# A decoder layer on one core: b2 added to the expert tiles' results by VectorE, an earlier weight split, fewer loads per tile and per batch, and another order of calls

### Which function is being tuned?

```python
# x [16,256,128] f32; ctx [16,64,128]; mask [16,256,64]
x = x + self_attention(layernorm(x), Wq, Wk, Wv, Wout)              # 16 heads of 8
x = x + cross_attention(layernorm(x), ctx, mask, Wq, bq, ..., bo)   # 16 heads of 64
# mixture of experts: 8 experts, the 2 best for each token
h = layernorm(x).reshape(-1, 128)
top_v, top_i = top_k(h @ w_router.T, 2)
weights = softmax(top_v)
for e in range(8):
    h1 = gelu(h @ w1[e].T + b1[e])                                  # 512 wide, erf form
    mixed += weights_of(e) * (h1 @ w2[e].T + b2[e])
x = x + mixed
```

### What was edited?

- b2 was added by two matmuls for each tile, with ones as weights and b2 in three bf16 pieces. These matmuls, the pieces, their DRAM tensor and their load for each tile are gone. b2 now lies repeated over the 128 partitions in the array of w2, and the copy of `down`'s result out of PSUM, done by ScalarE before, is now an addition of b2 done by VectorE.
- After the loop, VectorE splits w1 and the turned rows of tile t + 1 in the turn in which it split those of tile t before.
- One register per tile holds expert and place together (the table has one row in place of two, made in 14 steps in place of 13).
- The rows sent back lie in the order of the tokens, with both results of a token beside each other, and a batch is fetched in one DMA, not two.
- In the last six batches GpSimd weighs the first results, ScalarE the second ones, and VectorE adds each with one instruction per 256 columns.
- On every engine the calls in a pass of the loop stand in another order, and the place at which the pass is cut is another one.

```diff
-    w2_late = [w2_t[(LATE + n) % NW] for n in range(NW)] + [r[:, 0:FB * D + FB] for r in late]
-    b2_late = [b2p[(LATE + n) % NW][:, :] for n in range(NW)]
-    b2_late += [r[0:NPIECE, FB * D + FB:FB * D + FB + D // 2].bitcast(BF16) for r in late]
+    w2_late = [w2_t[(LATE + n) % NW] for n in range(NW)] + [r[:, 0:W2] for r in late]
...
             for m in range(TN // P):
-                eng.matmul(ps[:, m * D:(m + 1) * D], ones_b[0:NPIECE, :], b2_of(t), start=True, stop=False)
                 for f in range(FB):
                     last = eng.matmul(ps[:, m * D:(m + 1) * D], hidden[t % 2][:, f, m * P:(m + 1) * P],
-                                      w2_of(t)[:, f * D:(f + 1) * D], start=False, stop=(f == FB - 1))
+                                      w2_of(t)[:, f * D:(f + 1) * D], start=(f == 0), stop=(f == FB - 1))
             last.then_inc(sem["down"], 1)
...
@@ TensorE, one pass of the loop over batches (part) @@
-            times_v(a - 1, 7)
-            max_scores(a, 6)
-            values(a)
             turn_o(bb)
             turn_s(t[0])
             turn_s(t[1])
             max_scores(a, 7)
+            turn_attn(bb)
+            if j == -4:
+                fold(0, fxk, fxq)
+                fold(1, fxk, fxq)
+            warm(bb, "turn_x2")
...
             max_scores(a + 1, 5)
+            times_v(a, 7)
+            max_scores(a + 1, 6)
+            values(a + 1)
...
@@ ScalarE @@
-        def keep_y(t):
-            if t is None:
-                return
-            ac.wait_ge(*stored(t % NY, t))
-            ac.wait_ge("down", t + 1)
-            eng.activation(y[t % NY][:, :, :].rearrange("p m d -> p (m d)"), small.at("down", t)[:, 0:TN // P * D],
-                           ACT.Copy).then_inc(sem["y"], 1)
+        def weigh_second(b):
+            ac.wait_ge("gate_2", b + 1)
+            ac.wait_ge(f"y_in_{b % 4}", 16 * (b // 4 + 1))
+            for m in range(ST):
+                last = eng.activation(yb[b][:, 1, m, :], yb[b][:, 1, m, :], ACT.Copy, scale=gates[:, b, 1, m:m + 1])
+            last.then_inc(sem["weighed_1"], 1)
...
@@ VectorE @@
+        def add_weighed(b):
+            for k in range(2):
+                ve.wait_ge(f"weighed_{k}", b + 1 - FIRST[-1])
+                if k:
+                    ve.wait_ge("combine_0", b + 1)
+                eng.tensor_tensor(x3_all[:, b, :, :], x3_all[:, b, :, :], yb[b][:, k, :, :], ALU.add).then_inc(
+                    sem["combine" if k else "combine_0"], 1)
+
+        def keep_y(t):
+            if t is None:
+                return
+            ve.wait_ge(*loaded_in(t))
+            ve.wait_ge(*stored(t % NY, t))
+            ve.wait_ge("down", t + 1)
+            eng.tensor_tensor(y[t % NY][:, :, :], small.at("down", t)[:, 0:TN].rearrange("p (m d) -> p m d", d=D),
+                              w2_of(t)[:, FB * D:FB * D + D].unsqueeze(1).to_broadcast([P, TN // P, D]),
+                              ALU.add).then_inc(sem["y"], 1)
...
-            ve.wait_ge(f"y_in_{b % 4}", 32 * (b // 4 + 1))
+            ve.wait_ge(f"y_in_{b % 4}", 16 * (b // 4 + 1))
...
-        for t in range(sum(BESIDE.values()), len(TILES)):
-            split_s(t)
-            split_late(t)
-            place_rows(t)
+            max_keep(a + 1, 5)
+            max_keep(a + 1, 6)
+            normalise(bb + 1)
+        split_late(LATE)
+        split_s(LATE)
+        place_rows(LATE)
+        for t in range(LATE, len(TILES)):
+            if t > LATE + 1:
+                keep_y(t - 2)
+            if t + 1 < len(TILES):
+                split_late(t + 1)
+                split_s(t + 1)
+                place_rows(t + 1)
             if t in COMBINED_LATE:
                 combine(COMBINED_LATE[t])
+        keep_y(len(TILES) - 2)
+        keep_y(len(TILES) - 1)
         for b in range(FIRST[-1], NB):
-            combine(b)
+            add_weighed(b)
...
@@ GpSimd @@
+        def weigh_first(b):
+            po.wait_ge("gate_2", b + 1)
+            po.wait_ge(f"y_in_{b % 4}", 16 * (b // 4 + 1))
+            eng.tensor_tensor(yb[b][:, 0, :, :], yb[b][:, 0, :, :],
+                              gates[:, b, 0, :].unsqueeze(2).to_broadcast([P, ST, D]), ALU.mult).then_inc(
+                sem["weighed_0"], 1)
...
@@ SyncE @@
             if t < LATE + NW:
-                sp.wait_ge("down", t + 1 - NW)
+                sp.wait_ge("y", t + 1 - NW)
                 sp.wait_ge("place", t + 1 - NW)
             if t >= LATE:
                 sp.wait_ge("pv", 8 * NB)
                 sp.wait_ge("turn_o", 2 * NB)
-                sp.wait_ge("down", t + 1 - NL)
+                sp.wait_ge("y", t + 1 - NL)
                 sp.wait_ge("place", t + 1 - NL)
             event = loaded_in(t)[0]
-            x_at = eng.value_load(table[g][0:1, 1, i:i + 1], min_val=0, max_val=NE * STRIDE[g] // TN)
-            eng.dma_start(xs_of(t)[:, :, :], xs_dram[g][bass.ds(x_at * TN, TN), :].rearrange(
+            at = eng.value_load(table[g][0:1, i:i + 1], min_val=0, max_val=(NE * STRIDE[g] // TN + 1) * NE - 1)
+            expert = at % NE
+            eng.dma_start(xs_of(t)[:, :, :], xs_dram[g][bass.ds(at // NE * TN, TN), :].rearrange(
                 "(n p) d -> p n d", p=P)).then_inc(sem[event], 16)
-            expert = eng.value_load(table[g][0:1, 0, i:i + 1], min_val=0, max_val=NE - 1)
             if t < LATE:
                 eng.dma_start(f32(w1_t[t % NW]), w1_dram[bass.ds(expert * P, P), :]).then_inc(sem[event], 16)
             else:
                 eng.dma_start(w1_late[(t - LATE) % NL], w1.rearrange("e p f -> (e p) f")[bass.ds(expert * P, P), :]).then_inc(
                     sem[event], 16)
             eng.dma_start(w2_of(t), w2[bass.ds(expert * P, P), :]).then_inc(sem[event], 16)
-            eng.dma_start(b2_of(t), b2_dram[bass.ds(expert * NPIECE, NPIECE), :]).then_inc(sem[event], 16)
...
             if b >= 4:
-                sp.wait_ge(f"y_in_{b % 4}", 32 * (b // 4))
-            for k in range(2):
-                at = k * NT_ALL + b * S
-                eng.dma_start(yb[b][:, k, :, :], y_dram[at:at + S, :].rearrange("(m p) d -> p m d", p=P)).then_inc(
-                    sem[f"y_in_{b % 4}"], 16)
+                sp.wait_ge(f"y_in_{b % 4}", 16 * (b // 4))
+            eng.dma_start(yb[b].rearrange("p k m d -> p (k m) d"),
+                          y_dram[b * 2 * S:(b + 1) * 2 * S, :].rearrange("(p n) d -> p n d", p=P)).then_inc(
+                sem[f"y_in_{b % 4}"], 16)
```

More of the change, by code:

```diff
@@ L50 @@
 NY = 8
+W2 = FB * D + D + FB
 WARM = {"turn_x2": {j: 8 for j in range(5, 11)}, "rank": {j: 8 for j in range(0, 5)}, "turn_p": {j: 8 for j in range(0, 11)}}
@@ L220, in program @@
     skipped, x_at_f = sb("skipped", [P, TMAX]), sb("x_at_f", [P, TMAX])
-    table = [sb(f"table_{g}", [1, 2, NT[g]], I32) for g in range(len(GROUPS))]
+    table = [sb(f"table_{g}", [1, NT[g]], I32) for g in range(len(GROUPS))]
+    expert_at = sb("expert_at", [1, TMAX])
     zero_at = [sb(f"zero_at_{g}", [1, NE], I32) for g in range(len(GROUPS))]
@@ L226, in program @@
     nothing = sb("nothing", [P, TN // P, DW])
-    b2p = [sb(f"b2p_{n}", [NPIECE, D], BF16) for n in range(NW)]
-    setup_or_hidden, ctx_r = sb("setup_or_hidden", [P, 4 * 1024 + 16]), sb("ctx_r", [P, 2 * NB * T2], F32R)
+    setup_or_hidden, ctx_r = sb("setup_or_hidden", [P, 2 * FB * TN + NW * W2]), sb("ctx_r", [P, 2 * NB * T2], F32R)
     taken = 0
@@ L240, in program @@
     hidden = [part_of(setup_or_hidden, FB * TN).rearrange("p (f s) -> p f s", f=FB) for n in range(2)]
-    w2_t = [part_of(setup_or_hidden, FB * D + FB) for n in range(NW)]
+    w2_t = [part_of(setup_or_hidden, W2) for n in range(NW)]
     taken = 0
@@ L619, in route @@
                 return
-            pe.wait_ge("bo_wr_b2", 48)
+            pe.wait_ge("bo_wr", 32)
             pe.wait_ge("x3t", b + 1)
@@ L667, in tensor_program @@
             max_scores(a, 7)
+            turn_attn(bb)
[3 more added lines that the diff above has]
+            warm(bb, "turn_x2")
             up(t[0])
-            if j == -4:
-                vectors()
-            turn_attn(bb)
+            turn_s(t[2])
+            turn_x3(d - 1)
             for n in UNITS.get(j, ())[0:1]:
@@ L678, in tensor_program @@
                     value_side(n)
-            turn_x3(d - 1)
+            up(t[1])
+            if j == -4:
+                vectors()
             project(bb)
-            turn_s(t[2])
-            up(t[1])
             turn_max(a)
+            route(c)
             turn_s(t[3])
-            route(c)
             turn_x(l)
+            up(t[2])
+            down(t[0])
             for n in UNITS.get(j, ())[1:2]:
@@ L689, in tensor_program @@
                 value_side(n)
-            up(t[2])
-            down(t[0])
-            warm(bb, "turn_x2")
+            warm(bb, "turn_p")
             rank(c)
-            up(t[3])
             turn_x2(bb)
             max_scores(a + 1, 0)
-            warm(bb, "turn_p")
             down(t[1])
             turn_p(d, 0)
```

(126 more changed lines are left out.)

113 lines of the change are left out of this document (38 added, 75 removed).

### Where does the old version spend its time?

The page is one execution under the profiler, slowest core; times in us unless marked ns, Lnnn a source line. Parts: engine busy times, 40 slices in busy tenths (PEclk is TensorE's granted clock), DMA queues, the critical chain, the costliest instruction groups (busy, mean ns, idle before and its releaser), DMA issues.

```text
span 819.7 us, 16915 instructions
## 1 busy us (share of the span) xinstructions
PE 702.5 (86%) x5793; PEld 511.1 (62%) x5793; DVE 551.5 (67%) x1253; ACT 428.2 (52%) x798; POOL 475.4 (58%) x616
## 2 busy tenths in 40 slices
PE   3686789999999998988988888989898886999991
PEld 2562546657666575565655656575757775998881
DVE  8563878888888888888788882847444624446543
ACT  1135556665665745646636464666666442555450
POOL 1202245686686776966856653756567675764441
PEclk9676989999999988989989798999999997999996
DMA  4474774847757527346245278544352554767844
GB/s 158 84 211 151 198 181 119 227 131 203 175 184 206 141 77 179 103 102 140 78 89 137 81 235 209 138 126 120 102 171 74 185 169 133 200 196 226 248 130 116
DMA packets 127433, 125.67 MB, mean 153 GB/s; under 512 B 15684, under 2 KB 104668, under 8 KB 127348
## 3 DMA queue, kind: packets, MB, share of 16 engines
q1 hardware_dynamic: 118772, 114.42, 51.3%
q0 software_dynamic: 4992, 8.48, 3.0%
q10 hardware_dynamic: 3584, 1.70, 0.7%
HBM read 77.64 MB, written 48.34 MB: 154 GB/s over the span
## 4 chain that ended last, share of the span: by engine, by line
PE 51%; DVE 18%; SPq 10%; issue 7%; ACT 6%; DMA 6%; ACTq 2%; POOL 1%; DVEq 0%; POOLq 0%
DVE max_a L1134 8%; PE small L651 8%; PE small L582 7%; PE sums L503 6%; PE big L490 4%; PE small L568 4%; PE big L350 3%; PE big L352 3%; PE big L351 3%; PE big L364 3%; PE big L466 2%; ACTq L842 2%; DMA k_stack<-parts_dram 2%; SPq L1736 1%; SPq L1773 1%
## 5 line engine op out<-in xcount | busy, mean ns | idle before, releaser
L1134 DVE TENSOR_REDUCE max_a<-big 128x4 f32<-128x1024 f32 x99 | 117.7, 1217 | 46.5 <-PE big L466 46.4
L849 ACT ACTIVATE probs<-big 128x1024 f32<-128x1024 f32 x112 | 108.5, 1031 | 71.2 <-PE big L490 71.0
L1537 POOL TENSOR_TENSOR buffer<-buffer,max_b 128x1024 f32<-128x1024 f32 x32 | 60.9, 1903 | 52.5 <-DVE max_b L1211 52.5
L503 PE MATMUL sums<-probs,v_cols 128*32 128x256 f32 x1024 | 84.8, 405 | 0.3 <-ACT probs L849 0.3
L1580 POOL DMA_INDIRECT xs_dram<-xn,slots x64 | 65.0, 1015 | 32.0 <-DVE slots L1293 17.0
L651 PE MATMUL small<-setup_or_hidden 128*128 128x128 f32 x544 | 80.2, 291 | 0.0
L1497 POOL TENSOR_TENSOR rstd_b<-moments_b,eps_col 128x2 f32<-128x2 f32 x32 | 6.3, 197 | 110.3 <-DVE moments_b L1178 110.1
L651 PEld LDWEIGHTS small<-setup_or_hidden 128*128 128x128 f32 x544 | 67.1, 194 | 4.8
L1590 POOL DMA_INDIRECT y_dram<-key_or_y,places x48 | 48.7, 1015 | 28.5 <-ACT key_or_y L920 12.6
L1590 POOL DMA_INDIRECT y_dram<-y_more,places x44 | 44.6, 1015 | 29.3 <-ACT y_more L920 19.0
L582 PE MATMUL small<-buffer 128*128 128x128 f32 x512 | 61.2, 278 | 0.0
(11 more groups left out here) (278 smaller groups left out, 1922.3 us busy)
## 6 DMA issues: line engine op xcount, KB each, us to landing
fold_gh<-w_dram SPq DMA_DIRECT2D x21, 512.0 KB
setup_or_hidden<-w SPq DMA_DIRECT2D x34, 258.0 KB
buffer<-a_all SPq DMA_DIRECT2D x16, 512.0 KB, 5.8
buffer<-u_all SPq DMA_DIRECT2D x16, 512.0 KB, 3.7
u_all<-buffer SPq DMA_DIRECT2D x30, 256.0 KB, 3.6
parts_dram<-parts SPq DMA_DIRECT2D x32, 192.0 KB, 3.8
q_stack<-parts_dram SPq DMA_DIRECT2D x32, 192.0 KB, 4.4
k_stack<-parts_dram SPq DMA_DIRECT2D x32, 192.0 KB, 4.9
```

Source lines behind the costliest of these rows:

```text
L503: last = eng.matmul(sums[32 * k:32 * k + 32, (h0 // 4) * S:(h0 // 4 + 1) * S], v_cols[:, m, h0 + k, :], probs[u % NPROB][:, PLACE[k], :], ...
L849: eng.activation(probs[u % NPROB][:, :, :].rearrange("p h s -> p (h s)"), big.at("key", b, u)[:, :], ACT.Exp, scale=SCALE_A).then_inc(sem[ ...
L1134: eng.tensor_reduce(max_a[:, m, h0:h0 + 4].rearrange("p (a half) -> p half a", half=2), big.at("max", b, u)[:, :].rearrange("p (half a t) ...
L1537: eng.tensor_tensor(s_b[:, m, :, :], s_b[:, m, :, :], max_b[:, m, :].unsqueeze(2).to_broadcast([P, NX, T2]), ALU.subtract).then_inc(sem["s ...
```

### What were the times without the change?

| | before |
|---|---|
| three runs | 819.3, 821.52, 821.51 us; median 821.51 us |
| profiled execution | 821.57 us, span 819.7 us |
| PE busy | 702.5 us (86%) |
| DVE busy | 551.5 us (67%) |
| POOL busy | 475.4 us (58%) |
| ACT busy | 428.2 us (52%) |
| mean granted TensorE clock | 0.925 of full speed |
| chain that ended last | PE 51%, DVE 18%, SPq 10%, issue 7%, ACT 6%, DMA 6% |

### Faster or slower?

The kernel now needs 4.7% less time.

The changed kernel takes 783.06 us (median of 8 runs, 780.43 to 785.67) against 821.51 us before, a ratio of 0.9534 with a 95% interval of 0.9515 to 0.9554. The profiled execution has a span of 781.7 us, 38.0 us less. The forecast was 806.5 us, between 793 and 816: it is faster, as said, but by 38 us in place of 15.

The account below looks back on a forecast made before the run. TensorE was taken to bound the kernel nearly everywhere the change acts. From 821.5 us, 7.5 (late tiles), 3 (tiles beside attention), 2 (end) and 2.5 (order of calls) were subtracted, giving 806.5 us, range 793 to 816 us.

Parts of the forecast that it names:

- That TensorE bounds the late tiles, and that the b2 matmuls come off its path: Late tiles: TensorE, busy 48.2 of 50 us, sets the pace, so removing b2 matmuls shortens it; VectorE has room.
- A b2 matmul was counted with 0.15 us, 7.5 us for 25 late tiles: Late tiles: each b2 matmul costs TensorE 0.15 us, two per tile 0.30 us, so 25 tiles give back 7.5 us.
- That the register and the dropped loads have no gain of their own: Late tiles: shorter SyncE and queue work gains nothing by itself, since it did not hold up TensorE.
- The split one tile ahead: Late tiles: VectorE takes over about 0.4 us a tile; splitting one tile ahead keeps that off the path.
- For the tiles beside attention 3 us were counted: 21 tiles beside attention: the b2 matmuls' sum is 6.3 us; other waits absorb part, so half, 3 us, counted.
- For the end 2 us were counted: Kernel end: six fetches about 3 us, wider additions perhaps 5 us, a first weighing ahead of them; gain 2 us.
- The order of calls, 2.5 us in the sum: Loop passes: a better order could remove idle time, 7 us in 100; 2.5 us counted, wide spread either way.
- The way to a slower kernel: Between 100 and 700 us: new order adds 3.5 us idle per 100, costing 21 us; kernel 830 us; slower chance 0.06.

### Why was the prediction wrong in size, and what the runs show?

The main cause of the 38 us is that two limits of the late tiles were lifted at once, TensorE's b2 matmuls and SyncE's work for each tile. Either of them alone keeps the late tiles at about 100 us, and without both they take 83.2 us where the kernel before took 104.5: 21.3 us. The second cause, 10.6 us, is that the new order of calls ended most of the falls of TensorE's clock in passes 5 to 10, the six passes of attention and routing before the first tiles. The forecast of 15 us fell short by 23: by 13.8 us in the late tiles, by 8.1 us for the order of calls and by 3.5 us for the tiles beside attention, and it was 3.0 us too high for the end.

- **That TensorE bounds the late tiles, and that the b2 matmuls come off its path** was right, in a late tile and beside attention.
- **A b2 matmul was counted with 0.15 us, 7.5 us for 25 late tiles: this term failed.** 0.15 us is only the time from its start to the next one's. The matmul ahead of it took 0.21 in place of 0.12 us, and the first one behind it 0.21 in place of 0.11. A late tile went from 4.13 to 3.43 us: 0.35 us for each b2 matmul, 17.5 us for 25 tiles. With two such matmuls put back into the changed kernel a late tile took 4.13 us again and the kernel 806.87 us; over 128 rows in place of three they cost 0.12 us each and the kernel took 790.91 us. The last was a single execution, but 22 of its late tiles took the same 3.67 us. It is their three rows among matmuls of 128 rows, not bf16 beside f32.
- The Trainium skill (TensorE: Matmul & The Clock Gate, "Step-by-step: what each phase is for") says that weight loads are pulled ahead of matmuls in flight where the row groups do not conflict or where they go to the background buffer. Between matmuls of 128 rows the trace agrees: the f32 weights load 0.12 us ahead of their matmul. Around the three-row matmul the trace shows no such lead. The same page ("Why this matters for your kernels") says that one matmul of 32 rows takes the time of one of 128; for the matmul by itself the traces agree with it, 0.23 us at three rows and at 128, but in the stream it cost 0.35 us against 0.12.
- **That the register and the dropped loads have no gain of their own: this step failed as much.** SyncE needed 3.54 us for a tile's loads and 4.49 us with a fetch, against TensorE's 4.13 us. Most of that was hidden while the b2 matmuls were there; three late tiles had already taken 4.7, 7.4 and 5.0 us in place of 4.13, and in the changed kernel with the b2 matmuls put back none did. Without the b2 matmuls alone, SyncE set the pace: the late tiles of the kernel before then took 102.3 us in place of 104.5. With SyncE's old work put back into the changed kernel they took 100.7 us in place of 83.2, and the kernel 802.8 us. With the matmuls put back they took 99.6 us. Only without both is it 83.2 us. The forecast looked at what the old TensorE time hid, not at what the new one would uncover, though SyncE's issues were 10% of the chain before, its lines were some 47% of it between 700 and 800 us, and a row of its queue's timeline would have given 3.5 and 4.5 us.
- **The split one tile ahead** was taken to keep VectorE's added work off the path. VectorE was busy 39.2 of 50 us in late tiles and TensorE 50.0 of 50, which agrees, but it was not run by itself. With SyncE's long work and no b2 matmuls the late tiles took 102.3 us with the old split and 100.7 us with the early one, so it was no large part there; whether it or SyncE's shorter work removed the three slow tiles of the kernel before is not shown.
- **For the tiles beside attention 3 us were counted.** The changed kernel is 6.5 us shorter there. Taking the b2 matmuls out of the kernel before gave 10.5 us there; in the changed kernel putting them back cost 2.7 us. TensorE was idle for 29.4 us of the changed kernel's stretch, for 23.1 us of the old one's and for 23.0 us with the matmuls put back: most of their time there filled waits.
- **For the end 2 us were counted, and 1.0 us was lost.** The fetches take 3.59 us in place of 6.21, but the additions and not the fetches were the longer part. They take 6.66 us in place of 7.42, where 5 were counted, start later because GpSimd's weighing comes first (1.54 us for two batches), and end 10.49 us after the first fetch where it was 10.37. The fetches themselves start 5.9 us after the last `down` matmul in place of 5.4.
- **The order of calls, 2.5 us in the sum, gave 10.6 us, and by the clock, which the prediction did not look at.** It compared idle time. TensorE's idle time even grew a little in these passes: 2.6 to 4.1 us of each before, 3.5 to 4.5 us afterwards. But the granted clock read 0.86 to 0.93 before and 0.94 to 1.00 afterwards, with six falls from 2.4 to 1.2 GHz of 6.8 us each before and one afterwards. Before, the two groups of filling matmuls stood behind most of a stretch of 7 us with only short pieces of work; in the changed kernel they stand inside it. Put back behind it in the changed kernel they brought the falls and all 10.6 us of these passes back, and the kernel took 791.22 us. Moved forward in the kernel before they did not help: 826.01 us against 821.65 beside it. So their placement is needed in the new order, but it is not enough by itself; the rest of the cause stays open. The Trainium skill (TensorE: Matmul & The Clock Gate, "What's actually happening") says that the throttled state is the default and activity releases it, and the falls behind sparse stretches agree.
- **The way to a slower kernel** that was named, 3.5 us more idle time in 100 from a bad order, did not come: TensorE was busy 91.2 of 100 us between 200 and 300 us where it had been 93.0, at a clock of 1.00 in place of 0.97, and as many batches passed.

### What carries over to other kernels?

Before work is taken off the busiest engine, read the pace of every other engine and queue in that stage, the issuing engine's register work too, and compare it with the new time of the busiest one, not with the old. Read the cost of an instruction in a stream as the difference of the whole period with and without it, its neighbours' spacing included. Where TensorE has nearly the same idle time in two orders, compare the granted clock pass by pass; filling matmuls work by where they stand, and have to be tried in the order in which they will run.

### What did the runs show of the hardware that was not expected?

- A bf16 matmul of three rows and 128 columns between f32 matmuls of 128 rows costs 0.35 us; of 128 rows, 0.12 us. Both last 0.23 us by themselves.
- SyncE spends 3.54 us on a tile with two register loads and four DMAs whose issues add up to 1.36 us, and 2.35 us with one register load and three DMAs of 1.04 us: what lies between the issues, mostly register loads and arithmetic, weighs more than they do.
- With TensorE idle for no longer, the passes of the kernel before, with one fall to half clock of 6.8 us each, took 32 to 33 us, and those of the changed kernel without a fall 30.5 us.
